# Scan steps at four to five slots in every head pair and in the transition, a later second lane, and all value products behind the last down projection

**Profiler page.** How to read it: one execution, slowest core, us unless ns; L and a number is a source line. 1 busy time by engine, 2 the same in 40 slices (tenths; PEclk the granted TensorE clock), 3 DMA queues, 4 the chain that set the end, 5 groups by cost and what they waited for, 6 DMA issues and landing times.

```text
span 2688.0 us, 30182 instructions
## 1 busy us (share of the span) xinstructions
PE 2156.5 (80%) x10016; PEld 1314.5 (49%) x10016; DVE 1740.0 (65%) x3010; ACT 1203.2 (45%) x2526; POOL 1002.6 (37%) x717
## 2 busy tenths in 40 slices
PE   2878888897888978898788977889778887879475
PEld 1546544554445544465445644455444654446212
DVE  3434579555885569655796558946597556965594
ACT  2545355444544354353553535443554535435220
POOL 0105335251543415353352614535153442526150
PEclk9998889898998989999898989989999898989655
DMA  7105235241444315343253324434153532533260
GB/s 304 40 20 163 77 111 164 93 136 54 162 118 135 113 56 168 97 141 94 80 172 113 112 79 126 157 96 145 56 157 95 152 97 79 170 112 114 85 200 15
DMA packets 150522, 313.15 MB, mean 116 GB/s; under 512 B 19808, under 2 KB 29024, under 8 KB 149472
## 3 DMA queue, kind: packets, MB, share of 16 engines
q1 hardware_dynamic: 150368, 311.25, 37.2%
HBM read 298.98 MB, written 12.19 MB: 116 GB/s over the span
## 4 chain that ended last, share of the span: by engine, by line
PE 46%; DVE 24%; issue 12%; ACT 7%; DMA 5%; POOL 2%; SPq 1%; DVEq 0%; POOLq 0%; ACTq 0%
DVE work_b L1223 7%; PE bank L848 6%; DVE work_b L1231 5%; PE bank L604 4%; PE score_banks L724 4%; PE bank L756 4%; PE score_banks L544 4%; PE score_banks L545 3%; PE score_banks L546 3%; PE bank L544 3%; PE bank L545 2%; PE bank L546 2%; ACT work L1015 2%; PE score_banks L776 2%; DMA work<-c_rows 2%
## 5 line engine op out<-in xcount | busy, mean ns | idle before, releaser
L1015 ACT ACTIVATE work<-score_banks,work 128x128 f32<-128x128 f32 (+3 forms) x512 | 264.7, 527 | 453.9 <-DVE work L1316 453.6
L604 PE MATMUL bank<-work_b,ident_r 128*128 128x512 f32 x512 | 319.3, 710 | 147.1 <-DVE work_b L1231 140.6
L1223 DVE TENSOR_TENSOR_SCAN work_b<-work_b 128x512 f32<-128x512 f32 x256 | 365.1, 1427 | 45.0 <-POOL work_b L1509 23.1
L1316 DVE TENSOR_REDUCE work<-score_banks 128x2 f32<-128x256 f32 (+3 forms) x256 | 204.2, 818 | 229.9 <-PE score_banks L727 229.9
L1509 POOL TENSOR_TENSOR work_b<-work_b 128x512 f32<-128x512 f32 x176 | 238.3, 1357 | 218.7 <-DVE work_b L1223 163.1
L1542 POOL TENSOR_TENSOR work_b<-work,work_b 128x512 f32<-128x512 f32 x136 | 200.1, 1475 | 192.6 <-ACT work_b L1099 177.6
L1097 ACT ACTIVATE work<-score_banks 128x512 f32<-128x512 f32 x264 | 158.3, 600 | 221.0 <-PE score_banks L546 186.7
L724 PE MATMUL score_banks<-work 64*128 64x128 f32 (+3 forms) x1024 | 220.9, 511 | 30.2 <-POOL work L1520 30.2
L1025 ACT ACTIVATE headr<-bank 128x512 f32<-128x512 f32 x320 | 176.3, 596 | 141.9 <-PE bank L746 141.1
L1520 POOL TENSOR_TENSOR work<-work 128x512 f32<-128x512 f32 x64 | 108.0, 1687 | 303.3 <-DVE work L1309 302.8
L1542 POOL TENSOR_TENSOR work<-work,work_b 128x512 f32<-128x512 f32 x128 | 174.7, 1369 | 107.7 <-ACT work_b L1099 93.9
(11 more groups left out here) (233 smaller groups left out, 4515.4 us busy)
## 6 DMA issues: line engine op xcount, KB each, us to landing
work_b<-bc_rows SPq DMA_DIRECT2D x352, 256.0 KB, 3.4
work<-c_rows SPq DMA_DIRECT2D x512, 128.0 KB, 3.1
headr<-bc_rows SPq DMA_DIRECT2D x160, 256.0 KB, 3.4
workr<-wqk_split SPq DMA_DIRECT2D x64, 512.0 KB, 4.4
workr<-wg_low SPq DMA_DIRECT2D x24, 704.0 KB, 4.3
work<-in_wd SPq DMA_DIRECT2D x24, 704.0 KB, 4.1
workr<-wu_low SPq DMA_DIRECT2D x32, 512.0 KB, 4.6
wqk_split<-workr SPq DMA_DIRECT2D x16, 256.0 KB, 10.8
```

What stands on the lines that cost most here:

```text
L604: mm(bk[7][:, :], ident, hc[:, m % 2, :], start=(m % DS == 0), stop=(m % DS == DS - 1))\
L1015: ac(prob[:, p % 2, j, PROB_OFF[qb]:PROB_OFF[qb] + N], score_part(p, qb, j), ACT.Exp, bias=nmax[:, c:c + 1], accum_out=rsum[:, p % 2, c:c ...
L1223: V.tensor_tensor_scan(hs[:, m % 2, :], dA[:, m % 2, :], dBu[:, m % 2, :], 0.0, ALU.mult, ALU.add)\
L1316: last = V.tensor_reduce(nmax[:, 2 * qb:2 * qb + 2], score_banks[:, o:o + 2, c0:c0 + P * (qb + 1)], AX.X, ALU.max, negate=True)
```

**Timings so far.**

| what | before |
|---|---|
| time, median of 3 | 2682.95 us |
| the profiled execution's own time | 2690.09 us |
| its span | 2688.0 us |
| busy: TensorE / VectorE / ScalarE / GpSimd | 80% / 65% / 45% / 37% |
| mean granted TensorE clock | 0.908 |
| chain that ended last | TensorE 46%, VectorE 24%, issue 12%, ScalarE 7%, DMA 5% |
| leading lines of that chain | scan (L1223) 7%, down projection (L848) 6%, read product (L1231) 5%, sum over states (L604) 4% |
| time from the routing of one turn to that of the next | (2422.2 - 220.3) / 7 = 314.6 us |

**Computes.**

```python
# 1: attention, 16 heads of 64, rotary q and k, causal mask
attn = softmax(mask(q @ k.T) / sqrt(64)); x = x + ln((attn @ v) @ wo.T + bo)
# 2: 64 experts of 64 (6 of them weighted) and one shared expert of 128, all computed
h = silu(x @ eg) * (x @ eu); x = x + ln(shared + sum_e comb[t, e] * (h @ ed))
# 3: selective scan: 256 channels, 16 states each, along the 512 rows
x_in, z = split(x @ W_in.T); x_conv = silu(conv(x_in) + conv_b)
delta = softplus(dt_raw @ W_dt.T + b_dt)
h[t] = exp(delta * A) * h[t-1] + delta * B * x_conv; y = sum_s h * C
x = x + ln((y + x_conv * D) * silu(z)) @ W_out.T)
# 4: 8 experts of 64 and one shared, squared relu, gates truncated
x = x + ln(shared2 + sum_e prob[t, e] * (relu(x @ W1)**2 @ W2))
```

**Patch.** The scan's slots are 41 in the periods (7, 6, 5, 4, 5, 4, 5, 5) and six more in the transition, each stage one or two slots earlier; scan steps fall in periods 2 to 7 (5, 4, 5, 4, 5, 5) and four in the transition. The z halves are copied out of their bank, and one silu over both follows. Lane B's output projection, its turn, its second norm, the logits of layer 4 and the first up product move from the last period and the transition into the expert loop, and the rest of layer 4 begins nine steps later there. All eight value products stand in the beginning of a turn, on two banks. The scan's working tiles get an address region of their own. The same slot calls change in each engine's program; TensorE, ScalarE and VectorE are shown.

```diff
-        PER = 7
-        XP = 6
-        DECAY, SCAN, READ, SUM = XP + 8, XP + 9, XP + 10, XP + 11
-        SUMMED = SUM + NU - 1
+        SLOTS = (7, 6, 5, 4, 5, 4, 5, 5)
+        PLACES = {7: (0, 1, 2, 3, 4, 5, 6), 6: (0, 1, 3, 4, 5, 6), 5: (0, 1, 3, 4, 6), 4: (0, 2, 4, 6), 3: (1, 3, 5)}
+        START = [sum(SLOTS[:p]) for p in range(NP + 1)]
+        XP = 5
+        DECAY, SCAN, READ, SUM = XP + 7, XP + 8, XP + 9, XP + 10
+        END = SUM + NU
+        BY, BX = 11, 12
-        B0 = 3
+        B0 = 12
...
         def value_bank(i):
-            return bk[(4, 5, 3, 4, 5, 4, 5, 4)[i]]
+            return bk[4 + i % 2]
...
# TensorE
                 def slot(k):
-                    if k in (1, 2, 4, 5):
-                        xz((1, 2, 4, 5).index(k))
+                    if k < 2 * NI:
+                        xz(k)
...
-                    if k == SUMMED + 1:
-                        out_proj()
-                    if k == SUMMED + 3:
-                        turn_y(laneB, 1)
...
                 def step_b(t):
+                    if t == 2:
+                        logits2()
+                        up2(0)
...
                 def begin():
                     if A:
-                        for n in range(4, 2 * NT):
+                        scores(0, 1)
+                        for n in range(2 * NT):
                             values(n)
-                        scores(0, 1)
...
+                def place(p, n):
+                    if n in PLACES[SLOTS[p]]:
+                        slot(START[p] + PLACES[SLOTS[p]].index(n))
                 def period(p):
-                    slot(k)
+                    place(p, 0)
...
                 def next_turn(t):
-                    if 0 <= t - NJ - 4 < 4:
-                        values(t - NJ - 4)
-                    if t == NJ + 9:
+                    if t == NJ + 6:
                         scores(0, 0)
...
                     if A:
                         weigh(NP - 1)
+                    slot(START[NP])
+                    if A:
                         spread_inverse(NP - 1)
+                    slot(START[NP] + 1)
+                    if A:
                         project_out(NP - 1)
                         turn_y(laneA, 1)
-                    if B:
-                        turn_xn(laneB, 1)
-                        logits2()
-                        up2(0)
+                    slot(START[NP] + 2)
+                    slot(START[NP] + 3)
                     if A:
                         turn_xn(laneA, 1)
+                    slot(START[NP] + 4)
+                    if A:
                         expert_logits()
+                    slot(START[NP] + 5)
                     for j in range(NJ + LD):
                         if A:
                             experts(j)
+                        if B and j == 1:
+                            out_proj()
+                        if B and j == 3:
+                            turn_y(laneB, 1)
+                        if B and j == BX + 1:
+                            turn_xn(laneB, 1)
                         step_b(j - B0)
...
# ScalarE
                 def keep_z(i):
-                    ac(sz[:, i, :], bk[7][:, :], ACT.Silu).then_inc(sem["sz_done"], 1)
+                    ac(sz[:, i, :], bk[7][:, :], ACT.Copy).then_inc(sem["z_kept"], 1)
+                def gate_z():
+                    act.wait_ge(sem["z_kept"], since("z_kept") + NI)
+                    ac(sz, sz, ACT.Silu).then_inc(sem["sz_done"], 1)
...
                         exps(0, 0)
-                        for n in range(4, 2 * NT):
+                        for n in range(2 * NT):
                             keep_v(n)
...
# VectorE
+                    slot(START[NP])
+                    slot(START[NP] + 1)
                     if A:
                         keep_o(NP - 1)
-                    if B:
-                        norm_x(laneB, xB, b_turn[0])
+                    slot(START[NP] + 2)
                     if A:
                         ay = ask_y(laneA, 0)
-                    if B:
-                        keep_xT(laneB, 1)
+                    slot(START[NP] + 3)
                     if A:
                         ins = add_y(laneA, xA, x0, ay)
...
+                    slot(START[NP] + 5)
+                    if B:
+                        gate_y(1)
+                    if A:
                         route()
                     for j in range(NJ + LD):
+                        if B and j == TURN:
+                            by = ask_y(laneB, 1)
...
+                        if B and j == BY:
+                            link(add_y(laneB, xB, xB, by))
+                            bx = ask_x(laneB, xB)
+                        if B and j == BX:
+                            norm_x(laneB, xB, bx)
+                        if B and j == BX + 2:
+                            keep_xT(laneB, 1)
```

More of the change, by code:

```diff
@@ L185, in layers_kernel @@
         xin = piece(NI, S + DC - 1, lane="B")
-        ca, cb, u, sz, xs, delta, du, dBu, C01 = (piece(NI, S, lane="B") for _ in range(9))
+        ca, cb, u, sz = (piece(NI, S, lane="B") for _ in range(4))
+        SCANNED = at[("B", F32)]
+        xs, delta, du, dBu, C01 = (piece(NI, S, lane="B") for _ in range(5))
         bc_r = piece(S, dt=F32R, lane="B")
@@ L201, in layers_kernel @@
         pT2 = piece(S, dt=F32R, lane="B")
+        again("B", SCANNED)
         su = piece(2, S, lane="B")
@@ L463, in load_wu, with load_wg @@
                     sp.dma_start(wu_l[:, c % 2, 0:w.stop - w.start].bitcast(F32), wu_low[:, w]).then_inc(sem["wu_low_in"], 16)
+                def load_wg(c):
+                    w = slice(c * WCH * P, (c + 1) * WCH * P)
+                    if B and c == NJ // WCH - 1:
+                        sp.wait_ge(sem["hc_done"], since("hc_done") + NU)
+                    sp.dma_start(wg_l[:, w].bitcast(F32), wg_low[:, w]).then_inc(sem["wg_low_in"], 16)
                 def load_c(j):
@@ L489, in _ @@
                             load_wqk(p + 3)
-                        for k in range(PER * p, PER * p + PER):
+                        for k in range(START[p], START[p + 1]):
                             slot(k)
                     if not A:
+                        for k in range(START[NP], END):
+                            slot(k)
                         store_out()
@@ L500, in _ @@
                     sp.wait_ge(sem["pv_made"], since("pv_made") + NP)
+                    load_wg(0)
+                    for k in range(START[NP], END):
+                        slot(k)
                     sp.wait_ge(sem["wo_made"], since("wo_made") + NP)
-                    if B:
-                        sp.wait_ge(sem["hc_done"], since("hc_done") + NU)
                     for c in range(NJ // WCH):
                         w = slice(c * WCH * P, (c + 1) * WCH * P)
-                        sp.dma_start(wg_l[:, w].bitcast(F32), wg_low[:, w]).then_inc(sem["wg_low_in"], 16)
+                        if c:
+                            load_wg(c)
                         sp.wait_ge(sem["wg_low_in"], since("wg_low_in") + 16 * (c + 1))
@@ L579, in xz @@
                     elif i > NI:
-                        pe.wait_ge(sem["sz_done"], since("sz_done") + i - NI)
+                        pe.wait_ge(sem["z_kept"], since("z_kept") + i - NI)
                     c = slice(i * P, (i + 1) * P)
@@ L587, in xproj @@
                     wx = sm("wx").rearrange("p (i n) -> p i n", n=64)
[L588 removed]
+                    pe.wait_ge(sem["z_kept"], since("z_kept") + NI)
                     pe.wait_ge(sem["u_done"], since("u_done") + NI)
@@ L644, in up2 @@
                     c = slice(j * P, (j + 1) * P)
-                    if j == 0:
-                        wait_xT(laneB, 1)
-                    else:
+                    if j:
                         pe.wait_ge(sem["relu_done"], since("relu_done") + j)
-                    if j == 1 and A:
+                    elif A:
                         pe.wait_ge(sem["combT_done"], since("combT_done") + 1)
@@ L683, in values @@
                     t, hf = value_part(n)
-                    if n >= 3:
-                        pe.wait_ge(sem["v_kept"], since("v_kept") + (1, 2, 4, 5, 6)[n - 3])
+                    if n >= 2:
+                        pe.wait_ge(sem["v_kept"], since("v_kept") + n - 1)
                     tt, cc = slice(t * P, (t + 1) * P), slice(hf * 512, hf * 512 + 512)
@@ L694, in project @@
                     if p == 0 and since.turn:
-                        if kind == 0 and since.turn >= 2:
-                            pe.wait_ge(sem["x_out"], since("x_out"))
                         if kind == 1:
@@ L704, in project @@
                     if p == 2 and kind < 2:
-                        pe.wait_ge(sem["rope_terms"], since("rope_terms") + 6 + kind)
+                        pe.wait_ge(sem["rope_terms"], since("rope_terms") + 8 - kind)
                     if p >= 2 and kind >= 2:
@@ L715, in scores @@
```

(80 more changed lines are left out.)

23 lines of the change are left out of this document (4 added, 19 removed).

**After the run.** New time over old: 0.9721, so faster.

The changed kernel takes 2607.03 us (median of four, 2606.36 to 2607.86) against 2682.26 us (median of four): a ratio of 0.9721, 95% interval 0.9704 to 0.9738, or 75 us less. The forecast was 2645 us, range 2595 to 2695.

A forecast was written before the change was run, and what follows sets the result against it. Four scan-carrying pairs took 95.7 us, VectorE busy 85.1, TensorE 77.4; the expert stage was mostly TensorE. Terms -11 + 3 - 2 - 4.4 + 3.5 + 5.5 gave -5.4 us a turn, times seven -38: 2645 us, range 2595 to 2695.

The forecast's parts named there:

- What a step taken out of a crowded period is worth: Four head pairs with scan steps: a step costs 0.8 to 1.4 us; nine fewer at 1.2 us take off 11 us.
- the forecast's window: First turn, which has no second lane: seven pairs in 99 us, 14.1 us each.
- The steps' price in period 7 and the transition: Transition and last pair, which loses the out projection: nine steps and their sums cost 3 us, an estimate.
- The z copies: Z rows leave their bank by plain copies, so TensorE's wait of 2.60 us goes: minus 2 us.
- The value products: Leaving the last stretch TensorE fills: minus 4.4 us; entering the beginning ahead of projections and rotation chain: plus 3.5 us.
- Lane B's late work in the expert loop: Second lane's out projection, turns, logits and first up product enter the expert stage, TensorE busy 55.2 of 60.7 us: plus 5.5.

**Why the prediction was right in direction and too small.**

The main cause of the 75 us gain is the spread of the scan steps. Before, 32 of them crowded periods 2 to 6; after, 23 do, five stand in period 7 and four in the transition. Periods 1 to 7 and the transition together took 168.5 us a turn before and 155.2 us after: 13 us less, some 92 us over seven turns, of which the rest of the change, above all the longer expert loop, took a part back. With seven slots in each period again, none in the transition, and all else left as changed, these stages took 169.9 us, and the kernel 2717.8 us instead of 2607.0. The z copies, lane B's late work, the earlier weight loads and the new address region were not undone one at a time.

**What a step taken out of a crowded period is worth (forecast 1.2 us, 11 us in all).** This step failed. It priced a step by the difference between whole periods with and without steps, 0.8 to 1.4 us, and looked for the gain in four periods only. Those four periods fell by 17.0 us for the nine steps taken out of them, 1.9 us a step, and period 6 by 2.8 us more. Period 3 shows the price best, since only its steps changed, seven before and four after; its windows in turn 3, before and then after:

```profile
1022.23:1045.36 23.13, 19.25 (x113) 11.01 (x112) 21.55 (x25) 11.91 (x29) 13.89 (x10) 1.00 0.57 182
```

```profile
988.75:1007.39 18.64, 16.36 (x106) 10.00 (x105) 15.15 (x18) 10.25 (x27) 8.00 (x6) 1.00 0.38 119
```

VectorE was busy 93% of the full period. Its busy time fell by 6.4 us, 2.1 us a step, and the period by 4.5 us, 1.5 us a step: some 70% of VectorE's time came back. Two single runs with seven slots a period again agree on the engine: with half of VectorE's read product left out (1.8 us a period) period 3 was 1.25 us shorter, with half of TensorE's sum left out (2.6 us) 0.65 us. The price grows as a period fills: periods 1 to 5 of the first turn, without steps, took 13.8 us each (from score block to score block; the forecast's window gave 14.1), and period 3 took 18.6 us with four steps, 20.0 with five (the steps spread over the pairs alone) and 23.1 with seven, that is 1.2, 1.4 and 1.6 us a step. A price over the whole way from none to seven is a mean of these and too low for the last steps. Nine steps at 1.5 us are 13.5 of the 17.0 us. Most of the rest is in period 4, which fell by 5.4 us for two steps; the gating of the first half of the channels, two VectorE operations, moved from it to period 6 as well, and what that gave was not measured alone.

**The steps' price in period 7 and the transition (forecast plus 3).** Too low: plus 6.8 us, of which the transition has 4.3, from 21.3 to 25.6 us; it is 21.3 us again as soon as no step stands in it. Taking lane B's norm, logits and product out of it gave nothing: without steps and without that work it still lasts 21.3 us. The chain of waits in the transition of turn 3, before and then after (start us, us, what):

```profile
1128.71 2.40 PE bank L756 x16
...
1136.32 0.90 DVE stats_a L1129 x4
...
1137.91 1.02 POOL rstd_a L1496
...
1142.65 1.02 POOL rstd_a L1496
```

```profile
1081.90 0.32 SPq L475
...
1082.27 0.43 SPq L435
...
1082.74 5.32 DMA headr<-bc_rows
...
1088.15 0.97 DVE work_b L1261
1089.12 0.81 DVE stats_a L1159 x4
...
1090.62 1.91 POOL rstd_a L1538
...
1096.24 1.43 POOL rstd_a L1538
...
1104.23 1.87 PE bank L618 x2
```

Lane A's norm, which the experts wait for, begins 9.6 us behind the start of the transition (1079.49) instead of 7.6: VectorE's read product stands ahead of it and waits 2.0 us for its rows. These are issued (L435) in the same queue behind the first gate weights (L475), whose own issue waits for the last weighing, and land at 1088 us; their buffer had come free at 1076.3 us, with the end of the product that last read it. No run tried the rows ahead of the weights. Of the rest, GpSimd's two steps for the norms (L1538) took 1.3 us longer, and the last sum over states (L618) puts the first gate product off by 1.1 us.

**The z copies (forecast minus 2).** Near: period 0 fell by 1.6 us, and the wait of 2.60 us is gone. No run undid the copies alone.

**The value products (forecast minus 4.4 at the end of a turn, plus 3.5 at its beginning).** Neither came so: minus 0.9 and minus 1.4. At the beginning the forecast left out that the change also puts a score block ahead of the products. With that block put back behind them the beginning lasted 21.8 us, 3.3 us over before, just the term of the forecast; the early block is worth 4.7 us, because VectorE's row maximum of it stands ahead of lane B's residual and waited 7.34 us for the late block. At the end, the forecast took busy TensorE time for time on the path, in a window that begins right behind a wait. TensorE's timeline there, and the window of the 5.7 us that follow, before:

```profile
1237.58 0.76 PE L544 MATMUL bank<-xT_h_a,workr 128*128 128x512 f32 x1 [4.34 <-DMA workr<-wqk_split]
```

```profile
1237.60:1243.30 5.70, 5.70 (x12) 3.80 (x13) 2.10 (x3) 0.00 (x0) 1.66 (x1) 0.50 0.75 200
```

In each of turns 1 to 6 TensorE waited 3.7 to 4.6 us here, for the weights of the next sequence's first projections, and in the 5.7 us behind the wait it had a granted clock of 0.50 to 0.74. After the change this wait is 0.9 to 1.2 us, and a new one has come: 2.6 to 2.9 us for GpSimd's rotation sum, at a score block in front of five down projections; the 7.4 us behind it have a granted clock of 0.60 to 0.77. So the stretch fell by 2.0 us in these turns, though the products had left it and the old wait was shorter by some 3 us; in turn 7, with lane B's late norm now in it, it grew by 5.7 us. With four products put back at the end of the turn, and the first score block behind them again, the new wait was gone and the kernel took 2571.1 us, 36 us less: this part of the change is a loss. What shortened the old wait was not tested.

**Lane B's late work in the expert loop (forecast plus 5.5).** Near: plus 6.1 us; no run put that work back alone.

In sum the forecast had 5.4 us a turn and 11.0 came. The gain in periods 2 to 6 was 9 us larger (20 us instead of 11), the cost of the steps in period 7 and the transition 4 us larger, and the two ends of the turn gave 1.3 us more than the sum had for them. That the two ends came near their sum is luck: each of their two terms was wrong.

**What to carry to other kernels.**

Price work that is to leave a stretch by the busy time of the engine that fills that stretch to 90% and more, taken from a window of one period, and not by the difference to a stretch that another engine holds. Take that as the most it can give: here 70% of it came back. Work put into a waiting stretch is cheap only if its data are there: look where its loads stand in their queue. Of each product moved away, ask what the engine will wait for in its place, and look at what lies just outside the window: where a wait takes the product's place, its busy time is not gained.

**What the runs showed of the hardware.**

A scan step costs VectorE more when a GpSimd product or sum of the same size is already running as it starts, and GpSimd pays when it starts second. Over the whole profile after, a read product took 0.95 to 1.72 us (median 1.69) in the 54 cases where such a GpSimd operation was running at its start, and at most 0.69 us in the other 202, in 133 of which one started during it. A scan took 1.28 to 2.06 us (median 1.90) in 134 cases of the first kind, and at most 1.23 us in the other 122. The other way round, GpSimd's input product (L1549) took 1.39 to 2.01 us where a scan or read product was running at its start, and 1.09 to 1.10 us elsewhere. VectorE's and GpSimd's timelines of period 3 after show both orders; the first read product starts ahead of GpSimd's input product, the second behind its rotation sum:

```profile
992.18 0.67 DVE L1261 TENSOR_TENSOR work_b<-work_b 128x512 f32<-128x512 f32 x1
992.41 1.39 POOL L1549 TENSOR_TENSOR work_b<-work_b 128x512 f32<-128x512 f32 x1 [3.01 <-DVE work_b L1253]
...
998.13 2.14 POOL L1560 TENSOR_TENSOR work<-work 128x512 f32<-128x512 f32 x1 [4.33 <-DVE work L1332]
999.10 1.72 DVE L1261 TENSOR_TENSOR work_b<-work_b,headr 128x512 f32<-128x512 f32 x1
```

The Trainium skill says in "SBUF — State Buffer", under "Who interferes with whom", that a VectorE instruction with two inputs in SBUF contends with a GpSimd instruction that reads SBUF, and that the order of issue decides which of the two is held. The trace agrees (0.67 us ahead of the GpSimd operation, 1.72 us behind it). No run took GpSimd's products away, so how much of a crowded period this adds is not shown.
